# Order within a step: the fp16 halves of the probabilities ahead of the projections' copies

## The edit

ScalarE makes the fp16 half of the probabilities directly after the exponential and copies the high halves of the projections behind it. VectorE makes the fp16 residual first and the low halves of the projections behind it. As `landing[0]` and `landing[1]` hold weights at the start, SyncE's first two transposes get a wait for the projections that read them, which the old order implied.

```diff
             def transpose(p, v):
                 sp.wait_ge(lows16_made, p * STEPS + (v + 1))
+                if p == 0 and v < L:
+                    sp.wait_ge(proj_made, FIRST_GROUPS)
...
                     nc.scalar.activation(probs_ps[:, :], masked_scores[:, :], ACT.Exp, ...
-                projections(p, groups_of(last, g))
                 if exists(p, last, g):
                     act.wait_ge(probs_made, p * STEPS + (g + 1))
...
                     nc.scalar.activation(halves16[g % 2][:, 0, :], probs_ps[:, :], ACT.Identity,
                                          scale=UP).then_inc(highs16_made, 1)
+                projections(p, groups_of(last, g))
...
                 for graph in laid_in(p, last, g - 3):
                     graph_scale(graph)
-                projections(p, groups_of(last, g))
                 if exists(p, last, g):
                     dve.wait_ge(highs16_made, p * STEPS + (g + 1))
                     nc.vector.scalar_tensor_tensor(out=halves16[g % 2][:, 1, :], in0=probs_ps[:, :], scalar=UP,
                                                    in1=halves16[g % 2][:, 0, :],
                                                    op0=ALU.mult, op1=ALU.subtract).then_inc(lows16_made, 1)
+                projections(p, groups_of(last, g))
```

## The computation

```python
for k in range(2):
    q  = einsum('bnd,fd->bnf', x, Wq[k]) + bq[k]
    kk = einsum('bnd,fd->bnf', x, Wk[k]) + bk[k]
    scores = where(mask, -1e10, einsum('bof,bif->boi', q, kk) / SCALE)
    attn = where(mask, 0.0, softmax(scores, axis=2))
    ctx = einsum('boi,bid->bod', attn, x)
    ctx = einsum('bnd,ed->bne', ctx, Wc[k])
    x = layer_norm(x + ctx, ln_g[k], ln_b[k])
```

## Where the time went without the edit

| what | value |
|---|---|
| time, median of 3 runs | 771.82 us (770.2 to 774.39) |
| the profiled execution | 771.89 us, span 770.1 us |
| busy: TensorE | 738.0 us (96%) |
| busy: VectorE | 664.6 us (86%) |
| busy: ScalarE | 386.2 us (50%) |
| busy: GpSimd | 463.3 us (60%) |
| chain that ended last | TensorE 67%, VectorE 8%, DMA 7%, issue 6%, ScalarE 5% |

### Profiler output for the unedited kernel

How to read it: one execution, slowest core, us unless ns; L and a number is a source line. 1 busy time by engine, 2 the same in 40 slices (tenths; PEclk the granted TensorE clock), 3 DMA queues, 4 the chain that set the end, 5 groups by cost and what they waited for, 6 DMA issues and landing times.

```text
span 770.1 us, 14766 instructions
## 1 busy us (share of the span) xinstructions
PE 738.0 (96%) x5278; PEld 634.9 (82%) x5278; DVE 664.6 (86%) x1500; ACT 386.2 (50%) x582; POOL 463.3 (60%) x780
## 2 busy tenths in 40 slices
PE   7797999999999999999999999999999999999994
PEld 6676888887888888888888888888788888888873
DVE  4988789988999888998899988998899988888775
ACT  3445454544555545555455455454445454554541
POOL 4358866555666665655565656655566656565676
PEclk8999999999999999999999999999999999999999
DMA  8499695547997679454999588654699854546664
GB/s 296 112 256 209 130 191 129 109 98 169 226 228 169 129 193 191 83 112 94 236 218 219 112 180 186 130 109 98 153 234 226 172 108 83 106 88 103 130 137 97
DMA packets 295817, 120.31 MB, mean 156 GB/s; under 512 B 270016, under 2 KB 287424, under 8 KB 295744
## 3 DMA queue, kind: packets, MB, share of 16 engines
q1 hardware_dynamic: 295520, 118.84, 72.7%
q0 software_dynamic: 224, 0.53, 0.3%
HBM read 43.52 MB, written 8.39 MB: 67 GB/s over the span
## 4 chain that ended last, share of the span: by engine, by line
PE 67%; DVE 8%; DMA 7%; issue 6%; ACT 5%; POOL 4%; SPq 3%; DVEq 0%; ACTq 0%; POOLq 0%
PE proj_ps L709 17%; PE ctx_ps L809 10%; PE ctx_ps L811 10%; PE ctx_ps L810 10%; PE scores_ps L788 5%; PE scores_ps L789 5%; PE scores_ps L791 5%; DMA landing<-halves 4%; PE proj_ps L751 3%; DVE masked_scores L601 3%; ACT halves L495 3%; SPq L323 2%; DVE halves L663 2%; POOL penalty L252 1%; DMA adj_in<-in_adj 1%
## 5 line engine op out<-in xcount | busy, mean ns | idle before, releaser
L485 ACT ACTIVATE probs_ps<-masked_scores,neg_max 128x1024 f32<-128x1024 f32 x128 | 143.1, 1118 | 340.1 <-DVE neg_max L601 340.1
L809 PE MATMUL ctx_ps<-z,landing 128*128 128x256 f16 x1024 | 280.6, 274 | 3.5 <-DVE y L623 1.8
L811 PE MATMUL ctx_ps<-z,landing 128*128 128x256 f16 x1024 | 280.0, 273 | 0.0
L810 PE MATMUL ctx_ps<-z,landing 128*128 128x256 f16 x1024 | 279.9, 273 | 0.0
L663 DVE SCALAR_TENSOR_TENSOR halves<-probs_ps,halves 128x1024 f16<-128x1024 f32 x128 | 156.7, 1224 | 25.3 <-ACT halves L495 22.4
L601 DVE CUSTOM_DVE_ANT_0 masked_scores<-scores_ps,penalty 128x1024 f32<-128x1024 f32 x128 | 156.3, 1221 | 15.0 <-PE scores_ps L791 6.4
L422 POOL TENSOR_TENSOR var_eps<-moments,eps 128x1 f32<-128x1 f32 x126 | 23.9, 189 | 227.1 <-DVE moments L645 227.0
L495 ACT ACTIVATE halves<-probs_ps 128x1024 f16<-128x1024 f32 x128 | 130.0, 1016 | 8.0 <-DMA landing<-halves 7.6
L809 PEld LDWEIGHTS ctx_ps<-z,landing 128*128 128x128 f16 x1024 | 100.3, 98 | 28.6 <-issue 15.2
L788 PE MATMUL scores_ps<-k_high,q_high 128*128 128x512 f32 x256 | 111.6, 436 | 2.6 <-DVE neg_max L601 2.6
L811 PEld LDWEIGHTS ctx_ps<-z,landing 128*128 128x128 f16 x1024 | 100.5, 98 | 11.8
(11 more groups left out here) (100 smaller groups left out, 1219.6 us busy)
## 6 DMA issues: line engine op xcount, KB each, us to landing
adj_in<-in_adj SPq DMA_DIRECT2D x64, 512.0 KB, 4.7
nodes<-in_x SPq DMA_DIRECT2D x32, 256.0 KB, 3.7
out<-nodes SPq DMA_DIRECT2D x32, 256.0 KB, 4.7
landing<-halves SPq DMA_TRANSPOSE x128, 4.5
landing<-in_L_gnn_Wc SPq DMA_DIRECT2D x2, 256.0 KB, 7.7
landing<-in_L_gnn_Wq SPq DMA_DIRECT2D x2, 128.0 KB, 5.5
landing<-in_L_gnn_Wk SPq DMA_DIRECT2D x2, 128.0 KB, 6.2
gain<-in_L_gnn_ln_g POOLq DMA_DIRECT2D x1, 256.0 KB, 6.3
```

The source lines that it names most:

```text
L485: nc.scalar.activation(probs_ps[:, :], masked_scores[:, :], ACT.Exp, bias=neg_max[:, r:r + 1], scale=-1.0, accum_out=row_sum[:, r:r + 1]). ...
L809: nc.tensor.matmul(ps, high, zz[:, i, 0, :], start=i == 0, stop=False)
L810: nc.tensor.matmul(ps, high, zz[:, i, 1, :], start=False, stop=False)
L811: done = nc.tensor.matmul(ps, low, zz[:, i, 0, :], start=False, stop=i == TILES - 1)
```

## Expected

TensorE was taken to bound the kernel at 45.1 us a stage; the longer VectorE and ScalarE loop (10 to 22 us) and TensorE stalls (3 to 5 us), on top of 772 us, gave likeliest 792 us, range 778 to 806.

## Timing with the edit

Slower: a run takes 2.9% more time than it did.

The new order takes 794.45 us (median, 793.75 to 795.69) against 772.01 us before (six runs each): a ratio of 1.0287, 95% interval 1.0268 to 1.0305, so 22.4 us slower. The profiled execution took 795.66 us with a span of 793.9 us; the granted TensorE clock was 0.99 in both profiles, so the clock has no part in it.

What follows compares the result with a forecast made beforehand.

Steps and rivals of the forecast that it cites:

- TensorE sets the pace of the regular part: Steady part: TensorE's chain takes 45.1 us a stage; in the masking-to-masking loop beside it, masking waits only 0.14 us for scores.
- The new loop, summed from the rows of before: VectorE and ScalarE, masking to masking: serial, 5.46 us with one projection group, 6.16 with two; 46.5 us a stage against 45.1.
- That loop costs 10 to 22 us: VectorE and ScalarE's loop outlasts TensorE's: 0.6 to 1.4 us a stage, 10 to 22 us over 16 stages.
- the 0.6 to 1.4 that I took: Predicted cost in us per stage of the longer VectorE and ScalarE loop, with some overlap of VectorE's operations allowed.
- Late low halves stall TensorE in a few steps a stage: Projections whose bank or input the last low half frees get it about 1.2 us later, stalling TensorE: 3 to 5 us.
- No loss at the start and the changes of pair: The prediction gave no separate term for the start or the changes of pair; it counted the loop over 16 stages.

## Looking back

### Why the prediction was right, and which of its terms were off

**The main cause.** The kernel went from 772.0 to 794.5 us because the new order puts the projections' low halves at the very end of VectorE's step, behind a serial run of masking, exponential, fp16 half and residual. (A stage has eight steps, each with one or two projection groups; a regular stage is one away from the start, the changes of pair and the end.) This costs twice. First, TensorE waits for low halves that used to be ready: with xT computed ahead of z, so that the q and k projections find their input ready, the new order took 786.6 us, 7.8 less, while the same exchange in the old order changed nothing (771.6 us). Second, in steps with two groups the loop from one masking to the next became longer than TensorE's step: with half of the residual left out as well, in every step but the first two, the time fell from 786.6 to 772.6 us, 14.0 less, against 5.9 less (772.4 to 766.5) in the old order, so 8.1 us are put down to the longer loop. Of the fall in the new order 3.7 us lie in seven regular stages, where the old order gained nothing, 2.5 in the last stage, as in the old order, and most of the rest around the changes of pair. By the intervals of the runs, 7.8 and 8.1 are each good to some 2 to 3 us (an estimate). With xT ahead of z and the halved residual, the new order's regular stages take 45.1 us each, as those of the old order do with the halved residual.

**What is left.** 7.8 and 8.1 leave about 6 us: with the halved residual the new order (xT ahead of z) takes 772.6 us, the old one 766.5. Most of it lies at the three changes of pair. The fourth stage of each of the first three pairs takes 47.2 to 48.2 us against 45.3 to 45.9, of which the stage ahead of it gives back 0.5. There the fp16 half waits for a transposing DMA, up to 4.0 us against 3.5 in the old order. In the new order the low half of q stands behind that wait, and TensorE waits 1.7, 1.4 and 2.4 us for it and another 0.2 each for that of k; in the old order TensorE's waits for low halves in these stages are 0.5, 0.4 and 0.9 us. So these are late low halves again, by the traces. No experiment shows it: with the old order in that one step alone the time stayed (778.5 against 778.0 us), but TensorE's waits only passed to the next low half (1.6, 3.3 and 2.0 us instead of 1.8, 1.9 and 3.3), and no run undid the order over several steps. The first stage is longer too (52.2 against 49.8 us), but the start varies: the third stage began at 121.8 us in the kernel before and at 124.1 in the old order with xT ahead of z, two kernels of the same time. What the new order loses at the start stays open.

Point by point:

- *TensorE sets the pace of the regular part, and the masking-to-masking loop beside it has little to spare.* Right. The masking began about 0.1 us after VectorE was free before (residual's end 414.36, masking 414.50); after, two-group steps run at VectorE's pace without that gap.
- *The new loop, summed from the rows of before, takes 5.46 us with one group and 6.16 with two.* Nearly right: 5.41 and 5.98. Masking to exponential, exponential to fp16 half and fp16 half to residual came out as summed (1.26, 1.27 and 1.06 us). The low halves were mis-sized: back to back behind the residual, each advances VectorE by 0.59 to 0.67 us, where I took about 0.7, and the residual by 1.15, where I took 1.2.
- *That loop costs 10 to 22 us.* Too much. At 5.98 against 5.82 to 5.89 us in four steps it costs 0.5 us a regular stage, and one-group steps at 5.41 against 5.40 cost nothing. That is less than the 0.6 to 1.4 that I took: VectorE's operations overlap a little more than I allowed, and the last stage pays nothing (34.43 us both times). The 8.1 us that the runs give in all come near the lower bound only because the loop also costs time around the changes of pair, which the sum did not treat apart.
- *Late low halves stall TensorE in a few steps a stage, 3 to 5 us in all.* Right in kind, too small. Two steps in eight, those whose q or k reads the xT of the step before, went from 5.39 to 5.97 us: 1.1 to 1.2 us a regular stage, the larger part of its loss of 1.6 to 1.8. From the stalled q to the end of the next scores TensorE needs some 5.7 us (421.07 to 426.76), more than VectorE's 5.41, so nothing absorbs the stall. Undoing it gave 7.8 us net.
- *No loss at the start and the changes of pair.* Wrong by omission: the sum had no term for them. About 6 us lie there, most of them where the low half of q stands behind an fp16 half that waits for a DMA.

So it was luck that the total came within 3 us of the forecast 792: an overestimate of the loop was met by two terms that were too small or missing. The direction and the mechanism stand; the shares do not.

The Trainium skill (Perfetto Trace Analysis, Identifying the Most-Contended Engine) says that matmul busy time is a poor measure of how near TensorE is to its limit, and points to MFU (the arithmetic done as a share of the peak) and to the busy share of weight loads instead. The traces agree: with the same 5278 matmuls TensorE's busy time grew from 738.0 to 748.8 us in the slower kernel, while its weight loads went from 634.9 to 633.4 us (82% to 80% of the span).

The Trainium skill (Trainium Architecture — The Big Picture, Inside one NeuronCore) says that each engine runs an instruction stream of its own and that they meet only through semaphores. It fits what is seen here: VectorE's new order reached TensorE mainly through the semaphore that counts finished low halves. TensorE's waits for low halves grew from 10.6 to 27.6 us over the span, those for maskings went from 2.6 to 1.3, and all this with VectorE 82% busy.

### What to carry to other kernels

When an operation is moved forward in an engine's order, ask what it pushes back and who waits for that: here the probabilities' halves, wanted several steps later, displaced low halves that TensorE needs in the very next step. Sum the whole loop across the engines, start to start, and compare it with the pace of the engine that bounds the kernel; idle time that a small job used to fill becomes part of the loop when the job is moved behind the wait. Where a producer sits at the end of such a loop, the order of the groups inside the step decides whether its reader stalls (7.8 us here), and the exchange cost nothing in the old order (771.6 us). A wait on a DMA ahead of such jobs holds them all: look at the few places where it is long, not only at the regular part.

### What the runs showed of the hardware

- Operations of VectorE in a row overlap: the low half of z is shown with 0.74 us but the next starts 0.65 us after it, that of xT with 0.68 but the next starts 0.60 after. Sums of shown durations overrate such a run by some 0.08 us an operation here.
- ScalarE's wait for its own exponential costs nearly nothing here: the fp16 half starts 0.03 us after the accumulator read ends (417.26 + 0.19 to 417.48).
- The old order's loop by itself can be seen where scores lie ready after a change of pair: these maskings of the kernel before follow at 5.16, 5.64 and 5.16 us, below TensorE's 5.40 and 5.88. In the kernel after, no step with projections goes below 5.39 us.

The timeline of VectorE before, maskings after the third change of pair:

```profile
559.62 1.22 DVE L601 CUSTOM_DVE_ANT_0 masked_scores<-scores_ps,penalty 128x1024 f32<-128x1024 f32 x1
564.78 1.22 DVE L601 CUSTOM_DVE_ANT_0 masked_scores<-scores_ps,penalty 128x1024 f32<-128x1024 f32 x1
570.42 1.22 DVE L601 CUSTOM_DVE_ANT_0 masked_scores<-scores_ps,penalty 128x1024 f32<-128x1024 f32 x1
575.58 1.21 DVE L601 CUSTOM_DVE_ANT_0 masked_scores<-scores_ps,penalty 128x1024 f32<-128x1024 f32 x1
```
